# Cross attention of a decoder layer: half of the ones products become GpSimd adds, and the sums and the output product change places

## Chip, cores, metric

One core of one Trainium2 chip. The metric is the device time of one execution in microseconds; the kernel before takes 1295.29 us (median of three runs, 1294.16 to 1297.6). Names of engines: TensorE is PE in the profile, DVE is VectorE, ACT is ScalarE, POOL is GpSimd, SP is the engine that issues most DMAs.

## The reference, cut to what matters

A batch of 16 sequences of 256 tokens of width 256 passes a self attention block with 16 heads (called stage A below), a cross attention block with 8 heads (stages B and D) and a routed feed forward with 8 experts (stage C and the last part of the program). Each works on the normalised rows and is added to its input. The change touches the cross attention:

```python
Q = (query @ Wq).reshape(B, Sq, 8, 32); K, V likewise from ctx
scores = jnp.einsum('bqhd,bkhd->bhqk', Q, K) / sqrt(32)
attn1 = jax.nn.softmax(scores, axis=-1)
attn2 = jax.nn.softmax(scores - 1.0, axis=-1)
attn = attn1 - sigmoid(lambda_param) * attn2
attn_out = jnp.einsum('bhqk,bkhd->bqhd', attn, V).reshape(B, Sq, 256) @ Wo
q_enh = layer_norm(query + attn_out, ln1_g, ln1_b)
ffn = relu(q_enh @ ffn_w1 + ffn_b1) @ ffn_w2 + ffn_b2
return layer_norm(q_enh + ffn, ln2_g, ln2_b)
```

Both softmaxes are the same function (a constant drops out), so the kernel computes one and scales Wo by 1 - sigmoid(lambda).

## The kernel before

**Stages and turns.** The program is a pipeline over batches, written out by hand. A turn works on several batches at once: P reads and normalises a batch, A is its self attention one turn later, B the cross attention's attention part another turn later, D its feed forward, C the rows for the routing. PHASES lists the turns: 0 (P), 1 (PA), 2 (PAB), 3 (PABD), then a loop of 12 turns with all stages (phase 4, the main loop), turn 16 (ABDC), 17 (BDC), 18 (DC), 19 (C). Sixteen turns have stage B, fifteen of them also stage A. After the turns come the routing and the experts, which the change does not touch.

**Order.** Each engine runs its own program in order; semaphores tie them together. In the middle of a turn TensorE, ACT and DVE walk the same list, PLAN. ("score", "A", heads) is the score products of some heads on TensorE, their exponential on ACT (L857) and, for stage A, a product with a bias table on DVE (L1358, which reads a_p and eb, both in SBUF). ("weigh", "A" or "B", n) multiplies the exponentials of four heads by the values on TensorE. ("out", "D", n) is an eighth of D's second feed forward product. ("norm", st, n) divides by the softmax sums on DVE.

**The cross attention's weights.** b_p holds the exponentials, transposed: 128 keys on the partitions, by head (six slots), by key half (T = 2, so 256 keys), by 256 queries. weigh B n (L1716 to 1729) takes four heads, 0 to 3 or 4 to 7. For each key half it runs one block of value products (b_v against b_p) into the left half of a PSUM bank, and one block of ones products into the right half, which gives the softmax sums. A block has one product for each of the four heads, side by side in columns of the array; each product is two records in the trace. So a block is eight records, and weigh B n is four blocks: values, ones, values, ones. Its last instruction raises b_p_used. On that wait ACT (before it writes a slot of b_p again), SP (which then loads w11_low over b_p, for the next turn) and DVE's normalising.

**The end of a turn on TensorE.** After PLAN: A.wo (the output product of A, which waits for a_rec, the end of DVE's norm A 1), out 6, B.wo (rows_out of the cross attention, which waits until DVE has normalised B 0 and B 1), A.z (transposes of A's rows), out 7, A.h0 to A.h3 (A's hidden layer, a split product with a high and a low part), A.out, which reads the hidden layer's high part (ACT) and its rest (DVE, L1177). DVE after norm A 0, A 1, B 0, B 1: the sum with A.wo (L1368), the sum with B.wo (L1375, b_q), the low part of A.z (L1179), statistics, and then the rests of the hidden layer between other steps.

**ACT at the end of a turn.** After the last exponentials: the copy x1_keep (L867), which first waits for x1_kept2, then two scalings of c_x2 (L874), then the copy of A.z (L883), on which A.h0 waits.

**GpSimd in a turn.** The rests of the k part of A (L1019), then for D two adds (L1028, L1030) and x1_keep2 = x1_keep + a vector (L1034), which raises x1_kept2. Then it waits for a_ms (ACT's squares behind A.z) and goes through a_rz, an add (L1043) and small norms, to the end of the turn.

## Time and profile before

| | before |
|---|---|
| median of three runs | 1295.29 us |
| span of the profiled execution | 1292.8 us |
| TensorE busy | 1185.8 us (92%) |
| DVE busy | 845.0 us (65%) |
| ACT busy | 626.6 us (48%) |
| GpSimd busy | 417.6 us (32%) |
| one turn of the main loop | 59.10 us |

The trace is one execution. Times in it are microseconds from its start. The main loop's turns repeat each other, so one of them (560.26 to 619.36) is shown. A turn begins with TensorE's transposes of A's normalised rows. In a timeline a line is a run of equal instructions: its start, the time from the first one's start to the last one's end, the engine, the line of the code (a helper's, for most of TensorE), the operation, and in square brackets the engine's idle time before it and what ended that. A matmul's time holds its way through the array, so a run's end lies somewhat behind the next run's start.

### The profile page before, as it was taken

Reading aid. Unit: us, or ns where it says so; the run is one execution under the profiler, and the core shown is the slowest. Engines: PE = TensorE matmul, PEld = TensorE weight load, DVE = VectorE, ACT = ScalarE, POOL = GpSimd, SP = SyncE. Lnnn points to the kernel's source line nnn. Section 1 sums busy time; section 2 is a strip of 40 time slices with the busy share of each in tenths; the row PEclk is TensorE's granted clock in tenths of the full one; section 3 lists DMA queues with packets and bytes.
Section 4 is the critical chain, followed back from the end, with each engine's and each line's share of the span. In section 5 each row is a group of like instructions: output and inputs, shape, how many; then the busy total and the mean of one; then the engine's idle time right before and its main releaser. Section 6 shows DMA issues by size and latency. Waiting matters only on the chain.

```text
span 1292.8 us, 29943 instructions
## 1 busy us (share of the span) xinstructions
PE 1185.8 (92%) x9698; PEld 945.4 (73%) x9699; DVE 845.0 (65%) x2166; ACT 626.6 (48%) x1296; POOL 417.6 (32%) x711
## 2 busy tenths in 40 slices
PE   5487999999999999999999999999999726999998
PEld 3274778787777878787877778787877614888886
DVE  4727668677777777786777777776865664333332
ACT  3427355564647474655646474746553541222222
POOL 2310314142322314141423223141502413555554
PEclk9598999999999999999999999999999856999999
DMA  8502530303030321303030312213037401222221
GB/s 267 142 1 115 228 115 17 116 16 114 16 114 28 102 81 49 128 18 114 16 114 16 114 39 90 86 44 130 9 115 271 169 33 37 73 70 77 68 77 46
DMA packets 51769, 112.30 MB, mean 87 GB/s; under 512 B 7333, under 2 KB 38863, under 8 KB 44944
## 3 DMA queue, kind: packets, MB, share of 16 engines
q1 hardware_dynamic: 45456, 96.81, 22.0%
q0 software_dynamic: 5616, 14.43, 3.8%
q10 hardware_dynamic: 656, 0.52, 0.1%
q8 instruction: 25, 0.41, 0.1%
q14 instruction: 16, 0.13, 0.0%
HBM read 89.72 MB, written 22.94 MB: 87 GB/s over the span
## 4 chain that ended last, share of the span: by engine, by line
PE 75%; DVE 12%; ACT 5%; issue 5%; POOL 1%; DMA 1%; SPq 0%; DVEq 0%; ACTq 0%; POOLq 0%
PE bank L1601 68%; PE bank L1636 3%; DVE a_p L1358 2%; PE bank L1802 2%; ACT shared L862 2%; PE bank L1983 1%; ACT a_p L857 1%; DVE up_low L1168 1%; PE bank L1950 1%; DVE b_ql L1258 1%; DVE a_split L1285 1%; DVE a_split L1286 1%; DVE a_split L1284 1%; DVE a_ss L1295 1%; POOL shared L975 1%
## 5 line engine op out<-in xcount | busy, mean ns | idle before, releaser
L1601 PE MATMUL bank<-shared 128*128 128x256 f32 (+4 forms) x1728 | 319.1, 375 | 25.0 <-DVE shared L1528 12.2
L1601 PEld LDWEIGHTS bank<-shared 128*128 128x128 f32 (+2 forms) x1728 | 220.1, 166 | 85.5 <-issue 31.3
L1358 DVE TENSOR_TENSOR a_p<-a_p,eb 128x385 f32<-128x385 f32 x256 | 125.9, 555 | 74.2 <-ACT a_p L857 74.2
L1039 POOL TENSOR_SCALAR a_rz<-a_ms 128x2 f32<-128x2 f32 x16 | 3.1, 192 | 405.5 <-ACT a_sq L889 405.5
L857 ACT ACTIVATE a_p<-bank 128x385 f32<-128x385 f32 x256 | 105.1, 503 | 42.7 <-PE bank L1601 42.6
L1564 DVE TENSOR_TENSOR shared<-bank,shared 128x512 f32<-128x512 f32 x39 | 27.0, 691 | 94.1 <-ACT shared L924 94.1
L862 ACT ACTIVATE shared<-bank 128x512 f32<-128x512 f32 x128 | 66.1, 602 | 36.1 <-PE bank L1601 36.1
L1321 DVE TENSOR_REDUCE shared<-bank 128x2 f32<-128x512 f32 x128 | 79.4, 682 | 1.2 <-PE bank L1601 1.2
L1019 POOL TENSOR_TENSOR a_split<-a_sq,a_split 128x256 f16<-128x256 f32 x64 | 42.8, 700 | 103.0 <-ACT a_split L807 103.0
L1601 PE MATMUL bank<-down,shared 128*128 x312 | 73.7, 379 | 0.8 <-ACT shared L926 0.8
L1601 PEld LDWEIGHTS bank<-down,shared 128*128 128x128 f32 x312 | 59.0, 189 | 10.0 <-issue 1.0
L1601 PE MATMUL bank<-a_p,a_v 128*32 128x256 f32 (+1 forms) x1024 | 58.5, 347 | 7.9 <-DVE a_p L1358 6.2
L924 ACT ACTIVATE shared<-bank 128x512 f32<-128x512 f32 x39 | 23.3, 597 | 85.1 <-PE bank L1601 85.1
L1601 PE MATMUL bank<-w_low,a_hT_hi 128*128 128x256 f32 x224 | 62.9, 281 | 0.0
L1601 PE MATMUL bank<-w_hi,a_hT_low 128*128 128x256 f32 x224 | 62.6, 279 | 0.0
L1601 PE MATMUL bank<-w_hi,a_hT_hi 128*128 128x256 f32 x224 | 62.5, 279 | 0.0
L1091 POOL DMA_INDIRECT out_rows<-shared x39 | 39.5, 1013 | 70.6 <-DVE shared L1574 62.9
L975 POOL TENSOR_TENSOR shared<-shared,mhalf 128x2 f32<-128x2 f32 x80 | 58.1, 726 | 12.7 <-POOL shared L1007 6.6
L1601 PE MATMUL bank<-w0qk,a_xnT 128*128 128x512 f32 x128 | 60.0, 612 | 0.7 <-ACT a_xnT L750 0.7
L1601 PE MATMUL bank<-d_qT_hi,w_hi 128*128 128x256 f32 x256 | 58.1, 309 | 1.8 <-DVE d_qT_low L1179 1.8
L895 ACT ACTIVATE a_hT_hi<-bank 128x512 fp32r<-128x512 f32 x56 | 33.6, 599 | 52.8 <-PE bank L1601 52.8
L1601 PE MATMUL bank<-up_hi,m_xhi 128*128 x156 | 53.0, 421 | 0.3 <-issue 0.3
(251 smaller groups left out, 2928.9 us busy)
## 6 DMA issues: line engine op xcount, KB each, us to landing
w_low<-low_w SPq DMA_DIRECT2D x44, 1024.0 KB, 4.8
up<-in_L_ffn_up_w SPq DMA_DIRECT2D x8, 1024.0 KB, 14.4
x_in<-in_x SPq DMA_DIRECT2D x16, 256.0 KB, 2.7
shared<-in_ctx SPq DMA_DIRECT2D x16, 256.0 KB, 3.0
rows_x<-shared SPq DMA_DIRECT2D x16, 256.0 KB, 5.9
rows_skip<-shared SPq DMA_DIRECT2D x16, 256.0 KB, 6.2
down<-in_L_ffn_down_w SPq DMA_DIRECT2D x8, 512.0 KB, 12.4
toep<-a_hT SPq DMA_DIRECT2D x1, 3072.0 KB, 10.2
```

The lines of the kernel that those rows point to most:

```text
L857: nc.scalar.activation(a_p[:, head % NPA], ps[:, 0:SCOLS], ACT.Exp).then_inc(e_sem(f"A.s{head}"), 1)
L862: nc.scalar.activation(b_p[:, head % NPB].rearrange("p t s -> p (t s)"), ps[:], ACT.Exp).then_inc(e_sem(f"B.s{head}"), 1)
L895: nc.scalar.activation(flat(a_hT_hi[:, 2 * n:2 * n + 2]), ps[:], ACT.Relu).then_inc(sig["a_hhi"], 1)
L975: pool.tensor_tensor(out, in_, mhalf[:, 0:out.shape[-1]], ALU.pow).then_inc(sig[name], 1)
L1019: ins = pool.tensor_tensor(a_split[:, t, H0:, slot, :], hat[:, H0:], a_split[:, t, H0:, 0, :], ALU.subtract)
L1091: pool.indirect_dma_start(out=d["out"], out_offset=bass.IndirectOffsetOnAxis(ap=m_token[:, u], axis=0), in_=m_out[:, u], in_offset=None, b ...
L1321: dve.tensor_reduce(b_nm[:, n // 4, :, n % 4, 0:1], ps[:].rearrange("p (m s) -> p m s", s=S), AX_X, ALU.max, negate=True).then_inc(e_sem(f ...
L1358: tt(a_p[:, n_ % NPA], a_p[:, n_ % NPA], eb[:, n_], ALU.mult).then_inc(sig["a_p"], 1)
L1564: tt(m_h[:, u], bank[2 + 2 * u][:], m_sg[:, u], ALU.mult).then_inc(mig[u]["m_h"], 1)
L1601: return mm(out, lhsT=lhsT, rhs=rhs, start=first, stop=last, **kw)
L1636: ins = nc.tensor.transpose(ps[:, c * S + t * P:c * S + (t + 1) * P], x[:, t, c * P:(c + 1) * P], ident[:])
L1802: ins = nc.tensor.transpose(ps[:, g * P:(g + 1) * P], a_split[:, t, h:h + 2].rearrange("p h s d -> p (h s d)"), ident16[:])
```

## The change

weigh B n keeps its two blocks of value products and loses both blocks of ones products; its last instruction raises a new semaphore, b_v_used. GpSimd waits for that and adds, in place, the exponentials of the second key half onto those of the first, in SBUF: for heads 0 to 3 one instruction of 128 x 1024 elements, for heads 4 to 7 two of 128 x 512 (they lie in slots 4, 5, 0, 1). It then raises b_sum. A new step, sums(n), runs one block of ones products over the added half on TensorE after b_sum, and raises b_p_used. sums(0) stands in PLAN ahead of the scores of heads 12 to 15. sums(1) stands behind out 6, where B.wo was, and B.wo goes behind A.h0 (in the turn without A behind out 7). On DVE norm B 1 goes behind the sum with A.wo, and the sum with B.wo behind the low part of A.z. On GpSimd the new adds stand ahead of x1_keep2, with both waits for weigh B. Line numbers shift, as blank lines are dropped; the rest of the diff is that.

```diff
+PLAN += [("sums", "B", 0)]
 PLAN += [a_s(12, 13), a_s(14, 15), ("weigh", "A", 2), ("out", "D", 4), b_s(4, 5, 6, 7), ("weigh", "A", 3)]
-PLAN += [("out", "D", 5), ("weigh", "B", 1), ("norm", "A", 0), ("norm", "A", 1), ("norm", "B", 0), ("norm", "B", 1)]
+PLAN += [("out", "D", 5), ("weigh", "B", 1), ("norm", "A", 0), ("norm", "A", 1), ("norm", "B", 0)]
...
                 after(pool, "b_qb2", dd, 1)
                 pool.tensor_tensor(d_q[:], d_q[:], over_t(vecs[:, B1]), ALU.add).then_inc(sig["b_qb2"], 1)
+            if Bb:
+                for n in range(H1 // GROUP):
+                    after(pool, "b_v_used", b, n + 1)
+                    for slots in ((slice(0, 4),), (slice(4, 6), slice(0, 2)))[n]:
+                        ins = pool.tensor_tensor(b_p[:, slots, 0], b_p[:, slots, 0], b_p[:, slots, 1], ALU.add)
+                    ins.then_inc(sig["b_sum"], 1)
+            if Dd:
                 if Cc:
                     after(pool, "c_x2", c)
                 after(pool, "x1_kept", dd)
...
             if A:
                 ps = full(dve, it, "A.wo")
...
+            if Bb:
+                normalised(it, "B", 1, b_yT)
             if it.first == SPLIT_FROM - 1:
                 low_parts((1,))
+            if A and it.first >= SPLIT_FROM:
+                rest(it, "A.z", a_zT_low[:], a_zT_hi[:], "a_zhi")
             if Bb:
                 ps = full(dve, it, "B.wo")
...
-            if A and it.first >= SPLIT_FROM:
-                rest(it, "A.z", a_zT_low[:], a_zT_hi[:], "a_zhi")
...
                 for kt in range(T):
-                    for half in range(2):
-                        for j in range(GROUP):
-                            h = GROUP * n + j
-                            lhs = ones[:, 0:D1] if half else b_v[:, kt, h * D1:(h + 1) * D1]
-                            ins = product(ps[32 * j:32 * j + 32, half * S:(half + 1) * S], lhs, b_p[:, h % NPB, kt],
-                                          kt == 0 and half == 0, False, skip_group_check=True,
-                                          tile_position=(0, 32 * j))
-                ins.then_inc(sig["b_p_used"], 1)
+                    for j in range(GROUP):
+                        h = GROUP * n + j
+                        ins = product(ps[32 * j:32 * j + 32, 0:S], b_v[:, kt, h * D1:(h + 1) * D1], b_p[:, h % NPB, kt],
+                                      kt == 0, False, skip_group_check=True, tile_position=(0, 32 * j))
+                ins.then_inc(sig["b_v_used"], 1)
+
+        def sums(it, n):
+
+            ps = bank[BANK_OF[f"B.o{n}"]]
+            after(pe, "b_sum", it.batch("B"), n + 1)
+            for j in range(GROUP):
+                h = GROUP * n + j
+                ins = product(ps[32 * j:32 * j + 32, S:], ones[:, 0:D1], b_p[:, h % NPB, 0], False, False,
+                              skip_group_check=True, tile_position=(0, 32 * j))
+            ins.then_inc(sig["b_p_used"], 1)
...
             if Dd:
                 out_eighth(6)
             if Bb:
-                taken(pe, it, "B.o0")
-                taken(pe, it, "B.o1")
-                rows_out(it, "B.wo", b_yT, w1o)
+                sums(it, 1)
             if A:
                 taken(pe, it, "A.wo")
                 transposes(it, "A.z", a_xl)
             if Dd:
                 out_eighth(7)
+
+            def cross_rows():
+                taken(pe, it, "B.o0")
+                taken(pe, it, "B.o1")
+                rows_out(it, "B.wo", b_yT, w1o)
+
+            if Bb and not A:
+                cross_rows()
...
+                    if Bb and n == 0:
+                        cross_rows()
```

## Rows read from the trace of the kernel before

**Rows 1.** Page, part 1: engine, busy us (share of the span), x instructions.
```profile
PE 1185.8 (92%) x9698; PEld 945.4 (73%) x9699; DVE 845.0 (65%) x2166; ACT 626.6 (48%) x1296; POOL 417.6 (32%) x711
```

**Rows 2.** Busy time by window, one turn of the main loop; the next column is its length.
```profile
core 0: us, PE busy (x) PEld busy (x) DVE busy (x) ACT busy (x) POOL busy (x), PEclk, DMA share, GB/s
560.26:619.36 59.10, 58.62 (x543) 46.60 (x542) 45.22 (x116) 33.43 (x72) 17.46 (x35) 1.00 0.20 71
```

**Rows 3.** Table of waits: who waited for whom, us in total, times, longest us.
```profile
ACT a_zT_hi L883 <- PE bank L1636: 78.0, 14, 6.6
```

**Rows 4.** Timeline, TensorE, around weigh B 0: start, length, line, operation.
```profile
589.94 0.64 PE L1601 MATMUL bank<-shared 128*32 128x256 f32 x8
590.40 0.61 PE L1601 MATMUL bank<-shared,ones 128*32 128x256 f32 x8
...
591.81 0.51 PE L1601 MATMUL bank<-a_qk 64*128 64x256 f16 x8
592.43 0.86 PE L1601 MATMUL bank<-a_p,a_v 128*32 128x256 f32 x16
...
594.29 0.51 PE L1601 MATMUL bank<-a_qk 64*128 64x256 f16 x8
```

**Rows 5.** Timeline, DVE, products of heads 4 to 7 and last step before A.wo.
```profile
590.40 1.97 DVE L1358 TENSOR_TENSOR a_p<-a_p,eb 128x385 f32<-128x385 f32 x4 [0.41 <-ACT a_p L857]
...
600.47 0.45 DVE L1218 STREAM_TRANSPOSE a_yT<-shared 128x256 f32<-128x256 f32 x1
```

**Rows 6.** Timeline, TensorE, from weigh B 1 to A.h0.
```profile
600.04 0.64 PE L1601 MATMUL bank<-shared 128*32 128x256 f32 x8 [0.29 <-ACT shared L862]
...
601.90 1.99 PE L1601 MATMUL bank<-w0o,a_yT 128*128 128x256 f32 x8
603.73 2.75 PE L1601 MATMUL bank<-shared 128*128 128x256 f32 x12
606.32 0.60 PE L1636 MATMUL bank<-ident,a_xl 128*128 128x128 f32 x4
...
607.67 0.50 PE L1601 MATMUL bank<-a_zT_hi,w_hi 128*128 128x256 f32 x2
```

**Rows 7.** Timeline, ACT, from the last exponential to the copy of A.z.
```profile
599.85 0.64 ACT L867 COPY shared<-shared 128x512 f32<-128x512 f32 x1
600.36 1.12 ACT L874 ACTIVATE shared<-shared 128x256 f32<-128x256 f32 x2
606.96 0.59 ACT L883 CAST a_zT_hi<-bank 128x512 fp32r<-128x512 f32 x1 [5.49 <-PE bank L1636]
```

**Rows 8.** GpSimd's idle stretch (timeline), and its adds grouped by line and shape.
```profile
608.54 0.19 POOL L1039 TENSOR_SCALAR a_rz<-a_ms 128x2 f32<-128x2 f32 x1 [25.40 <-ACT a_sq L889]
...
L1028 POOL TENSOR_TENSOR shared<-shared 128x512 f32<-128x512 f32 x16 | 20.7, 1294 | 47.4 <-DVE a_split L1338 47.4
...
L970 POOL TENSOR_TENSOR shared<-shared 128x256 f32<-128x256 f32 x1 | 0.7, 724 | 4.8 <-DMA shared<-in_L_ffn_scale 4.8
```

**Rows 9.** GpSimd add beside DVE instructions (two timelines), and all of line 1330.
```profile
1029.87 1.30 POOL L1028 TENSOR_TENSOR shared<-shared 128x512 f32<-128x512 f32 x1
...
1029.95 2.91 DVE L1330 SCALAR_TENSOR_TENSOR shared<-shared 128x256 f32<-128x256 f32 x2 [1.62 <-POOL shared L1003]
...
L1330 DVE SCALAR_TENSOR_TENSOR shared<-shared x32: 472/475/1501, 222.1 to 1046.8; 128x256 f32<-128x256 f32 x32
```

**Rows 10.** Busy time by window, two sparse stretches and what followed; PEclk after POOL.
```profile
107.20:111.00 3.80, 1.53 (x22) 1.02 (x19) 1.47 (x2) 3.67 (x7) 0.00 (x0) 0.97 0.56 236
1011.30:1016.60 5.30, 0.70 (x5) 0.49 (x5) 2.73 (x8) 1.84 (x2) 0.93 (x2) 0.88 0.90 340
1018.00:1020.00 2.00, 2.00 (x11) 2.00 (x11) 1.13 (x3) 2.00 (x2) 0.75 (x2) 0.50 0.00 0
1022.00:1024.00 2.00, 2.00 (x19) 2.00 (x18) 2.00 (x3) 1.26 (x4) 1.92 (x2) 0.97 0.00 0
```

**Rows 11.** Timeline, TensorE, turn 17: B.wo and out 7.
```profile
1008.45 2.83 PE L1601 MATMUL bank<-shared 128*128 128x256 f32 x12 [0.72 <-issue]
```

More of the change, by code:

```diff
@@ L439, in _build @@
         "b_loaded": 16, "b_stats": T, "b_mv": T, "b_norm": 2, "x1_kept": 1, "x1_kept2": 1, "b_xl": T, "b_hi": 2,
-        "b_p_used": H1 // GROUP, "b_rec": 3 * C, "b_stats2": T, "b_mv2": T, "b_norm2": 2, "b_q": T, "b_qb2": 2, "d_qhi": 1,
+        "b_v_used": H1 // GROUP, "b_sum": H1 // GROUP, "b_p_used": H1 // GROUP, "b_rec": 3 * C, "b_stats2": T, "b_mv2": T, "b_norm2": 2, "b_q": T, "b_qb2": 2, "d_qhi": 1,
         "c_stats": T, "c_mv": T, "c_norm": 2, "c_gain": T, "c_x2": T, "c_stats2": T,
@@ L1860, in turn @@
                     weigh(it, st, n)
+                if what == "sums":
+                    sums(it, n)
                 if what == "out":
```

## Prediction

> **What bounds the kernel now.** I read the page's busy shares first: TensorE is busy 92% of the span, and no other engine over 65% [rows 1]. The busy time of one stretch shows it sharper: a turn of the main loop takes 59.10 us, and TensorE is busy for 58.62 of them, at the full granted clock [rows 2]. There are 12 such turns (phase 4), and the turns before and after (3 and 16) look alike. So in a turn only 0.5 us is TensorE's waiting: matmul time taken away could be gained in full, but any new wait on TensorE is lost in full, as there is hardly a gap that could take it. The table of waits then shows who has room: ACT waits up to 6.6 us for TensorE before it copies A.z (the transposed rows of stage A), 78 us in all [rows 3], and GpSimd stands idle for 25.40 us of a turn before a_rz [rows 8]. GpSimd's idle stretch is where the adds are put; ACT's wait is the cover of another step (below).
>
> **What is removed.** In weigh B, value blocks and ones blocks alternate, eight records each, and a block begins 0.43 us after the one before [rows 4]. Of four ones blocks in a turn two go: 2 x 0.43 = 0.87 us a turn. With 16 turns that have stage B this is 13.9 us, if all of it is on the path.
>
> **The first add, and where the gain of weigh B 0 goes.** weigh B 0 gets 0.87 us shorter (the second ones block goes, the first is moved to the step "sums"). What stands behind it are scores of A and weigh A 1. weigh A 1 starts at 592.43 [rows 4], right after DVE's four products of heads 4 to 7, which begin at 590.40 and take 1.97 us, to 592.37 [rows 5]. So DVE sets that start, and the 0.87 us turns into a TensorE wait: nothing is gained here.
>
> GpSimd adds 128 x 1024 elements in one instruction. No such shape is in the trace; 256 elements take 0.72 us and 512 take 1.29 [rows 8], so I extend that line: 1.29 + 2 x 0.57 = 2.43 us (bounds 2.3, the slope alone, and 2.6, 1.29 twice). It can start when the values are through, 589.94 + 0.43 + 0.64 = 591.0. GpSimd alone would be done at 593.6, before TensorE wants the sums at 594.2; by that count it is hidden.
>
> But DVE is then in the middle of its products, each of which reads two operands from SBUF. What such an instruction does beside a GpSimd add shows in one place: at 1029.87 GpSimd starts a 1.30 us add, at 1029.95 DVE starts two instructions with two SBUF operands, and they take 2.91 us together, the slowest of that line 1501 ns where the median is 475 [rows 9]. DVE stood still until the add was over. So I take the add to hold up DVE for nearly its whole length: it is let in when the product of head 5 ends (about 591.3), and heads 6 and 7 come 2.3 us later. weigh A 1 then starts at 594.7. Bounds: 0 (DVE is not held) and 2.6. I take 2.3, as the row with the same pair of engines shows a hold of 1.0 us or more for an add of half the length. If instead GpSimd has to wait for all products, TensorE waits about as long at "sums", so the order of the two engines matters little.
>
> The Trainium skill, SBUF — State Buffer, "Who interferes with whom", states this as a rule: a DVE instruction with two SBUF inputs and a GpSimd instruction that reads SBUF shut each other out, and the one that issues first keeps the port to its end. It speaks against this change, and the trace agrees (1501 beside 475 ns).
>
> sums(0) itself adds one block ahead of the scores of heads 12 to 15: 0.43 us. Those scores were at 594.29 [rows 4] and come 2.3 + 0.43 = **2.7 us** later, and everything of the turn that depends on them with them: the last exponentials, weigh B 1 (600.04) and DVE's normalising.
>
> **The second add and GpSimd's moved step.** weigh B 1 is 0.87 us shorter too. A.wo stood at 601.90, as DVE's last transpose for it ended at 600.92 [rows 5, 6] and TensorE was done at 600.04 + 4 x 0.43 = 601.76; now both end at 2.7 after 600.92, so A.wo is only 1.85 late: here the block that left is gained. Behind it, two GpSimd adds of 512 (1.24 us pitch and 1.29, 2.5 us) start at about 600.04 + 2.7 + 0.43 + 0.64 = 603.8 and end at 606.4. DVE reads PSUM or one operand then, so I charge no hold. TensorE needs 1.83 us for A.wo and 0.86 for out 6 (12 records in 2.6 us [rows 6]), until 606.4, so sums(1) waits hardly 0.1.
>
> The costly part is the order on GpSimd. The x1_keep2 add (L1034, 512 elements, so 1.29 us) used to run right behind D's two adds, ahead of GpSimd's idle stretch, and is now queued **behind** both waits for weigh B. On ACT, the copy x1_keep (L867) waits for it, and behind that copy stand two scalings (L874) and the copy of A.z (L883), on which A.h0 waits. So: second adds done 606.4, x1_keep2 607.7, L867 0.6 us, L874 1.1 us, L883 0.6 us [rows 7], all in order: A.z copied at 610.05, A.h0 at 610.15. Before, L867 ran at 599.85 and ACT waited 5.49 us for A.z [rows 7]; that cover is used up. A.h0 stood at 607.67 [rows 6]: it is 2.5 us late, and TensorE, done with sums(1), A.z (0.44) and out 7 (0.86) at 608.3, waits some 1.8 us.
>
> **B.wo moved behind A.h0.** It was eight records of 0.216 us, 1.73 us, ahead of A.z, where TensorE now waits anyway; behind A.h0 it delays A.h1 and all after it: 2.5 + 1.73 = 4.25 us late. (With no wait at A.z the move would cost nothing.) DVE's sum of B.wo, its statistics and the rests of the hidden layer behind them come later as well, and A.out reads those rests. DVE has 13.9 us of idle time in a turn [rows 2]; I take 0.35 us for it, between 0 and the 1.73 us of the move itself. GpSimd's norms and ACT's a_xl follow, but TensorE reaches the next turn's transposes 4.6 us later too, so they keep their lead. SP's load of w11_low waits for the sums now; it is wanted only in the next turn, 20 us on, and DVE, which waits for the two row stores queued behind it, does so only near the end of the turn: nothing.
>
> A turn: 2.7 - 0.87 + 0.65 (more wait at A.h0) + 1.73 + 0.35 = **4.6 us**.
>
> **The clock.** The new wait before weigh A 1 leaves TensorE with two small score groups, 0.44 us of work, between 591.0 and 594.7. In a stretch with 1.53 us busy of 3.80 the granted clock fell right at its end (mean 0.97), and in one with 0.70 busy of 5.30 as well (0.88); 1018 to 1020 then shows 0.50, the lower of the two levels (1.2 GHz) [rows 10]. Our stretch is emptier than the first, but in both cases the emptiness was also spread otherwise. In the second case a mean of 0.88 over 5.30 us puts the fall 1.3 us before the end, at 1015.3, and 0.97 in 1022 to 1024 puts the rise at 1022.1: 6.7 us, which at half speed lose 3.3 us where TensorE is the bound. So a turn pays between 0 and 3.3; I take 1.2, as the fall depends on where the wait lies and the rows show both.
>
> **The sum**, on the profiled execution (span 1292.8): turns 3 to 16, 14 x 4.6 = 64.4. Turn 2 has no stage D, so no x1_keep2 and no ACT wait: 2.6 (the hold and the blocks 0.85 at A.z, and B.wo behind it). Turn 17 has no stage A: TensorE waits for each add, 1.25 us at the first (out 3 covers half of it), and at the second for 2.5 us of adds, sums and normalising where before it waited 0.72 [rows 11]: 3.5 together. Clock: 15 x 1.2 = 18. In all 88.5: span 1381. The median shown is 2.5 us over this span, so 1384.
>
> **Rivals.** (1) DVE is not held. Speaks for it: only two instructions of that kind meet a long add in this trace. Then the wait of ACT for x1_keep2 still stands, a turn costs 0.43 - 0.87 + 0.6 + 1.73 + 0.35 = 2.2, no clock is lost: 14 x 2.2 + 0.3 + 3.5 = 35, 1330 us. (2) The clock falls in every turn and stays down as long as in [rows 10]: 15 x 3.3 instead of 18, 1416 us. (3) The other side: the removed blocks are gained and the adds are hidden, 1295.3 - 13.9 = 1281 us. Its place is L867: if the adds and x1_keep2 are through before A.z is transposed, nothing new waits. That needs GpSimd's three instructions (3.8 us by rows) within about 2 us, and no hold of DVE. That 16 adds of 512 elements have a mean of 1294 ns [rows 8] speaks against it. (4) The costs and the gain cancel, within 0.3%: needs (1) with half of ACT's chain hidden.
>
> **How the numbers follow.** Forecast (hold, ACT's wait, the clock falling in part of the turns, 1360 to 1402) 0.60; (1) 0.13; (2) 0.17; (3) 0.06; (4) 0.04. The range, 1325 to 1405, takes in the forecast, (1) and about half of (2). Slower by over 0.3%, about what a measurement of this kernel can tell from no change: 0.90; within: 0.04; faster: 0.06.
>
> **What would show it.** In the profile after: L1358 with a slowest instruction of about 2.9 us, once a turn; TensorE waiting for DVE before weigh A 1 by over 2 us; L867 released by GpSimd, no longer free to run; TensorE waiting for L883 before A.h0 by 1.5 to 2 us; slices of the granted clock under 9 in the main loop. A slowest L1358 near 0.5 us (four take 1.97 now) proves the hold wrong, an L883 that still waits for TensorE proves the GpSimd order harmless, and a clock of 1.00 in a steady turn takes 18 us off.

## The result and the profile after

The changed kernel takes **1395.9 us** (median of 4 runs, 1394.2 to 1400.9) where the kernel before took 1296.4 beside it: 1.077 times as long, interval 1.075 to 1.080. The forecast was 1384, range 1325 to 1405. The profiled execution has a span of 1393.9 us, 101.1 over the 1292.8 of before.

Part 1 of the page after, and from its part 2 the granted clock in 40 slices:

```profile
PE 1217.2 (87%) x9442; PEld 945.3 (68%) x9443; DVE 875.5 (63%) x2166; ACT 625.1 (45%) x1296; POOL 495.0 (36%) x759
...
PEclk9589999999999999999999999999999975999999
```

TensorE is busy for longer than before (1217.2 us, 1185.8 in [rows 1]) although it runs 256 records fewer: part of its work was done at the lower clock. The slices hardly show that. One is 35 us long, and a few microseconds at half speed still round to 9.

Busy time by window, after, from one a_rz of GpSimd to the next (columns as in [rows 2]):

```profile
203.32:266.79 63.47, 58.81 (x526) 45.90 (x526) 46.90 (x116) 33.31 (x72) 22.28 (x38) 1.00 0.19 64
266.79:333.58 66.79, 61.63 (x525) 46.81 (x526) 47.24 (x116) 33.31 (x72) 22.11 (x38) 0.95 0.18 64
597.24:662.85 65.61, 60.45 (x525) 46.54 (x526) 47.21 (x116) 33.31 (x72) 22.13 (x39) 0.97 0.19 65
```

A turn took 59.1 us before [rows 2]. The first of these windows, the end of turn 3 and most of turn 4, is the only steady one at a clock of 1.00, although weigh A 1 waits 2.66 us in it too. Of the 12 that follow, up to turn 16, eight are like the last row (0.97, 65.5 to 65.7 us) and four like the middle one (0.95, 66.7 to 66.8). Their mean is 65.99, 6.9 over before: 12 x 6.9 = 83 of the 101 us. The rest: 8.4 in the two windows ahead of them, 2.8 in turn 2, 1.5 ahead of it and 5.4 behind the last. The 1.5 lies where stage B has not begun: from the start to the first a_rz the profiled executions of this case take between 68.9 and 71.7 us, so it can't be put down to the change.

GpSimd, after (timeline; the three adds that matter here):

```profile
641.76 2.41 POOL L960 TENSOR_TENSOR shared<-shared 128x1024 f32<-128x1024 f32 x1 [9.32 <-PE bank L1525]
656.00 2.50 POOL L960 TENSOR_TENSOR shared<-shared 128x512 f32<-128x512 f32 x2 [11.83 <-PE bank L1525]
658.45 1.28 POOL L966 TENSOR_TENSOR shared<-shared 128x512 f32<-128x512 f32 x1
```

DVE in the same turn (timeline), and all products of the line L1284, which was L1358 (shortest, median and longest in ns):

```profile
640.94 6.00 DVE L1284 TENSOR_TENSOR a_p<-a_p,eb 128x385 f32<-128x385 f32 x8 [0.41 <-ACT a_p L788]
...
656.28 0.45 DVE L1153 STREAM_TRANSPOSE shared<-shared 128x256 f32<-128x256 f32 x1
656.76 0.42 DVE L1155 TENSOR_TENSOR shared<-bank,shared 128x256 f32<-128x256 f32 x1
...
665.79 0.69 DVE L1305 TENSOR_TENSOR shared<-bank,shared 128x512 f32<-128x512 f32 x1 [3.15 <-PE bank L1525]
...
672.00 0.69 DVE L1104 SCALAR_TENSOR_TENSOR a_hT_low<-bank,a_hT_hi 128x512 fp32r<-128x512 f32 x1 [0.21 <-DVE shared L1328]
```

```profile
L1284 DVE TENSOR_TENSOR a_p<-a_p,eb x256: 545/552/2702, 48.1 to 1047.3; 128x385 f32<-128x385 f32 x128
```

The first add takes 2.41 us, and once a turn a product that normally takes 0.55 us takes 2.70: DVE stands still for 2.15 us, nearly as long as the add lasts. The eight products of heads 4 to 11 take 6.00 us, twice the 1.97 of four [rows 5] and 2.06 more. Beside the second adds (656.00 to 658.50) DVE's steps read PSUM or one operand of SBUF, and keep their lengths of 0.45 and 0.42.

TensorE, after, from weigh A 1 to the next turn (timeline):

```profile
645.11 1.51 PE L1525 MATMUL bank<-a_p,a_v 128*32 128x256 f32 x16 [2.66 <-DVE a_p L1284]
646.55 2.01 PE L1525 MATMUL bank<-shared 128*128 128x256 f32 x4
648.49 0.64 PE L1525 MATMUL bank<-shared,ones 128*32 128x256 f32 x8
649.06 0.51 PE L1525 MATMUL bank<-a_qk 64*128 64x256 f16 x8
...
654.71 1.07 PE L1525 MATMUL bank<-shared 128*32 128x256 f32 x16 [0.28 <-ACT shared L793]
655.73 1.99 PE L1525 MATMUL bank<-w0o,a_yT 128*128 128x256 f32 x8
...
661.97 0.50 PE L1525 MATMUL bank<-a_zT_hi,w_hi 128*128 128x256 f32 x2 [1.33 <-ACT a_zT_hi L814]
...
663.75 1.89 PE L1525 MATMUL bank<-shared 128*128 128x256 f32 x8
665.29 0.59 PE L1525 MATMUL bank<-a_zT_hi,w_hi 128*128 128x256 f32 x2
...
669.74 0.28 PE L1525 MATMUL bank<-w_hi,a_hT_hi 128*128 128x256 f32 x1
...
672.75 0.39 PE L1525 MATMUL bank<-w_hi,a_hT_hi 128*128 128x256 f32 x1 [0.53 <-DVE a_hT_low L1104]
...
676.38 0.60 PE L1559 MATMUL bank<-ident,a_xl 128*128 128x128 f32 x4
```

Row by row, against before, with the scores of heads 4 to 7 laid over each other (589.50 before, 640.04 after, so 50.54 is taken off): weigh A 1 is 2.14 late (592.43 in [rows 4]) behind a wait of 2.66 for DVE. The scores of heads 12 to 15 are 4.23 late: weigh A 1 and out 3 together take 3.38 (645.11 to 648.49), before 1.86 (592.43 to 594.29 in [rows 4]), which is 1.52 for the lower clock; and sums(0) adds 0.57. weigh B 1 is 4.13 late; it takes 1.02 to A.wo, before 1.86 [rows 6], so A.wo is only 3.29 late; A.h0 3.76, behind a wait of 1.33; the next turn's first transposes 6.48 (619.36 is the end of the turn in [rows 2]).

ACT at the end of the turn (timeline), and two rows of the table of waits, all after:

```profile
659.76 0.62 ACT L798 COPY shared<-shared 128x512 f32<-128x512 f32 x1 [5.10 <-POOL shared L966]
660.29 1.09 ACT L805 ACTIVATE shared<-shared 128x256 f32<-128x256 f32 x2
661.28 0.56 ACT L814 CAST a_zT_hi<-bank 128x512 fp32r<-128x512 f32 x1
```

```profile
ACT shared L798 <- POOL shared L966: 76.5, 15, 5.1
...
PE bank L1525 <- DVE a_hT_low L1104: 6.3, 12, 0.5
```

The copy x1_keep (L798, was L867 in [rows 7]) now waits 5.10 us for GpSimd's x1_keep2 add (L966), and then ACT runs its three steps without a pause up to A.z's copy (L814). Before, it was ACT that waited for TensorE there, 78 us in all [rows 3]. The last row is new: TensorE waits for the rest of the hidden layer, once in each of the 12 turns of the main loop.

### The profile page after: what moved, and what is told of

Its sections match the earlier page's. It is cut to its first block, busy times and chain, and to the rows that moved or that the text cites. A ratio compares the mean times of both kernels' runs of the same rounds, so it can differ in the third digit from the quotient of the medians.

```text
span 1393.9 us, 29503 instructions
## 1 busy us (share of the span) xinstructions
PE 1217.2 (87%) x9442; PEld 945.3 (68%) x9443; DVE 875.5 (63%) x2166; ACT 625.1 (45%) x1296; POOL 495.0 (36%) x759
## 4 chain that ended last, share of the span: by engine, by line
PE 61%; DVE 16%; issue 10%; ACT 6%; POOL 4%; DMA 1%; DVEq 1%; ACTq 0%; SPq 0%; POOLq 0%
PE bank L1525 55%; PE bank L1559 2%; DVE a_p L1284 2%; POOL shared L960 2%; PE bank L1730 2%; ACT shared L793 2%; DVE a_hT_low L1104 2%; PE bank L1919 1%; POOL shared L966 1%; ACT shared L805 1%; DVE shared L1118 1%; ACT a_p L788 1%; DVE up_low L1096 1%; PE bank L1886 1%; DVEq L154 1%
## 5 line engine op out<-in xcount | busy, mean ns | idle before, releaser
L1525 PE MATMUL bank<-shared 128*128 128x256 f32 (+4 forms) x1728 | 328.8, 383 | 24.5 <-DVE shared L1455 12.2
L1525 PEld LDWEIGHTS bank<-shared 128*128 128x128 f32 (+2 forms) x1728 | 226.5, 171 | 88.6 <-issue 33.6
L1284 DVE TENSOR_TENSOR a_p<-a_p,eb 128x385 f32<-128x385 f32 x256 | 156.6, 678 | 105.1 <-ACT a_p L788 105.0
L960 POOL TENSOR_TENSOR shared<-shared 128x512 f32<-128x512 f32 (+1 forms) x48 | 79.2, 1665 | 343.4 <-PE bank L1525 343.4
L1525 PE MATMUL bank<-a_p,a_v 128*32 128x256 f32 (+1 forms) x1024 | 64.5, 375 | 43.8 <-DVE a_p L1284 43.8
L1525 PEld LDWEIGHTS bank<-a_p,a_v 128*32 128x32 f32 x1024 | 29.6, 120 | 71.1 <-DVE a_p L1284 43.3
L1525 PE MATMUL bank<-a_zT_hi,w_hi 128*128 128x256 f32 x224 | 48.7, 299 | 17.5 <-ACT a_zT_hi L814 17.1
L901 POOL TENSOR_TENSOR shared<-shared,mhalf 128x2 f32<-128x2 f32 x80 | 58.0, 725 | 13.9 <-POOL shared L932 7.9
## 6 DMA issues: line engine op xcount, KB each, us to landing
up<-in_L_ffn_up_w SPq DMA_DIRECT2D x8, 1024.0 KB, 13.9
```

The lines of the kernel that those rows point to most:

```text
L901: pool.tensor_tensor(out, in_, mhalf[:, 0:out.shape[-1]], ALU.pow).then_inc(sig[name], 1)
L960: ins = pool.tensor_tensor(b_p[:, slots, 0], b_p[:, slots, 0], b_p[:, slots, 1], ALU.add)
L1284: tt(a_p[:, n_ % NPA], a_p[:, n_ % NPA], eb[:, n_], ALU.mult).then_inc(sig["a_p"], 1)
L1525: return mm(out, lhsT=lhsT, rhs=rhs, start=first, stop=last, **kw)
```

## The experiments

All are edits of the changed kernel. The last two columns go by the 12 windows from one a_rz to the next, from the end of turn 4 to most of turn 16. The kernel before stands at 59.07 there, at full clock.

| run | us | ratio to before (95%) | mean of 12 turns | turns with a clock below 1.00 |
|---|---|---|---|---|
| the change | 1395.9 | 1.075 to 1.080 | 65.99 | 12, four of them at 0.95 |
| e2_tiny_add | 1336.8 | 1.028 to 1.034 | 61.99 | 0 |
| e3_out3_first | 1356.2 | 1.043 to 1.051 | 63.12 | 0 |
| e4_split_add | 1374.3 | 1.057 to 1.062 | 64.27 | 10 |
| e1_keep2_first | 1372.0 | 1.055 to 1.062 | 64.08 | 9 |
| e5_wo_first | 1366.5 | 1.049 to 1.055 | 63.70 | 12, four of them at 0.95 |
| e6_tiny_keep | 1319.0 | 1.014 to 1.020 | 60.81 | 0 |
| e7_all | 1335.6 | 1.025 to 1.031 | 61.33 | 5 |
| e8_second_only | 1316.0 | 1.011 to 1.016 | 60.27 | 0 |
| e9_stats_early | 1377.8 | 1.058 to 1.064 | 64.61 | 11 |
| e12_second_stats | 1304.5 | 1.003 to 1.007 | 59.37 | 0 |
| e10_second_wo | 1302.9 | 1.001 to 1.004 | 59.13 | 0 |
| e11_second_wo_stats | 1302.2 | 1.000 to 1.004 | 59.14 | 0 |

**The hold, taken away.** GpSimd keeps its instruction, its wait and its place, but the first add covers 8 of 256 queries.

```diff
-  ins = pool.tensor_tensor(b_p[:, slots, 0], b_p[:, slots, 0], b_p[:, slots, 1], ALU.add)
+  q = slice(0, 8) if n == 0 else slice(0, S)
+  ins = pool.tensor_tensor(b_p[:, slots, 0, q], b_p[:, slots, 0, q], b_p[:, slots, 1, q], ALU.add)
```

> One cost taken away: the first add covers only 8 of the 256 queries (32 elements a partition instead of 1024), so the sums of heads 0 to 3 lack the second key half for the other queries; all waits and semaphores stay. My theory: the long add holds up DVE's products (one of 2.7 us a turn, 2.14 us late at weigh A 1), and the wait that this makes on TensorE lets the granted clock fall (2.1 to 3.3 us a turn). Both go: the slowest product is below 0.8 us, TensorE's clock is 1.00 in every turn of the main loop, and 15 x 4.5 = 67 us go: about 1329 us. Rival 1: the wait at weigh A 1 comes from the order of TensorE's work and not from the add: unchanged, 1396. Rival 2: the hold goes but the clock falls elsewhere all the same: 15 x 2.1 = 32 us off, 1364.

The products (the same line, one further down here):

```profile
L1285 DVE TENSOR_TENSOR a_p<-a_p,eb x256: 545/553/610, 47.7 to 988.6; 128x385 f32<-128x385 f32 x128
```

No product is held, no turn loses clock, and a turn is 4.0 us shorter. That is the hold and what the clock lost through it: 2.1 and 1.9, by the rows above and the sum below. At 59 us for the whole kernel the two together are the largest cause. The run came out 8 us above what was expected, as a turn gains 4.0 us and not 4.5.

**The same add in four pieces.** This asks whether DVE gets in between.

```diff
-  for slots in ((slice(0, 4),), (slice(4, 6), slice(0, 2)))[n]:
+  for slots in ((slice(0, 1), slice(1, 2), slice(2, 3), slice(3, 4)), (slice(4, 6), slice(0, 2)))[n]:
```

> The first add in four instructions of one head each (256 elements, 0.72 us as one row of the kernel before has it) instead of one of 1024. My theory: the two engines shut each other out instruction by instruction, so DVE gets its products in between; heads 6 and 7 are late by two short adds, 1.3 us instead of 2.1, no product takes over 1.4 us, and the clock falls in fewer turns; sums(0) may then wait for the last part. Between 10 and 45 us off: 1350 to 1386. Rival: GpSimd runs its four instructions back to back and DVE stands for all of them, 4 x 0.72 = 2.9 us: 14 x 0.4 = 6 us slower, about 1402, with a product of over 3 us.

GpSimd's adds, the products of the line, and TensorE's weigh A 1, in this kernel:

```profile
632.44 3.80 POOL L960 TENSOR_TENSOR shared<-shared 128x256 f32<-128x256 f32 x4 [9.33 <-PE bank L1525]
```

```profile
L1284 DVE TENSOR_TENSOR a_p<-a_p,eb x256: 545/554/1087, 49.2 to 1026.7; 128x385 f32<-128x385 f32 x128
```

```profile
634.71 0.86 PE L1525 MATMUL bank<-a_p,a_v 128*32 128x256 f32 x16 [1.57 <-DVE a_p L1284]
```

The two engines take turns: the four adds take 3.80 us instead of 2.41, the longest product 1.09 instead of 2.70, and weigh A 1 waits 1.57. The products of heads 4 to 7 are through sooner, but all eight still take 5.98 us. A turn is 1.7 us shorter, and 10 of 12 still lose clock. Splitting shares the hold out and does not remove it.

**The same hold, with work in front of it.** out 3 stands ahead of weigh A 1.

```diff
-  a_s(10, 11), ("weigh", "A", 1), ("out", "D", 3)]
+  a_s(10, 11), ("out", "D", 3), ("weigh", "A", 1)]
```

> The clock told apart from the hold: out 3 of stage D goes ahead of weigh A 1, into the stretch where TensorE waits 2.66 us for DVE. The hold itself stays (slowest product 2.7 us). My theory: the wait shrinks by the 1.0 us of out 3, to about 1.6 us, and with less idle time the clock keeps its upper level in most turns: 14 x (1.0 + 2.4) = 48 us off, 1348 us, and 1.00 as the mean clock of a steady turn. Rival: the clock falls as before, as the stretch is still too empty: only 14 us off, 1382 us, with a clock of 0.95 to 0.97.

TensorE (timeline), then two turns by window, in this kernel:

```profile
622.93 1.13 PE L1525 MATMUL bank<-shared 128*128 128x256 f32 x4
625.67 0.86 PE L1525 MATMUL bank<-a_p,a_v 128*32 128x256 f32 x16 [1.61 <-DVE a_p L1284]
```

```profile
198.31:262.16 63.85, 60.24 (x526) 46.53 (x526) 47.05 (x116) 33.33 (x72) 22.28 (x38) 0.97 0.19 66
...
577.81:640.90 63.09, 58.81 (x525) 45.91 (x526) 47.25 (x116) 33.33 (x72) 22.13 (x38) 1.00 0.18 67
```

The product held longest still takes 2710 ns, and out 3 fills 1.1 us of the wait. The granted clock stays at 1.00 in all 12 windows; in turn 4, just ahead of them (the first row by window), it fell once, behind the same wait of 1.61 us. A turn gains 2.87: 1.0 from the cover, and 1.9 that can only be the clock, since everything behind it waits as before (A.h0 1.3 us, the rest of the hidden layer 0.5). The run came out 8 us above what was expected.

**The order on GpSimd.** x1_keep2 ahead of both adds, as it was before the change.

```diff
-            if Bb:
-                for n in range(H1 // GROUP):
-                    after(pool, "b_v_used", b, n + 1)
...
             if Dd:
...
                 pool.tensor_tensor(x1_keep2[:], x1_keep[:], over_t(vecs[:, B2]), ALU.add).then_inc(sig["x1_kept2"], 1)
+            if Bb:
+                for n in range(H1 // GROUP):
+                    after(pool, "b_v_used", b, n + 1)
...
```

> One part undone: GpSimd's x1_keep2 add stands ahead of both adds of exponentials again, as in the kernel before. My theory: ACT's copy x1_keep (L798 of the changed kernel) waits only for this; 5.1 us a turn of ACT's wait go, A.z is copied as soon as it is transposed, and A.h0 starts when out 7 is through, 1.3 us earlier than in the changed kernel. 14 turns have stages A, B and D: 14 x 1.3 = 18 to 20 us off, about 1376 us. Rival: B.wo's place behind A.h0 and the sums decide, ACT's wait is hidden behind them: unchanged, 1396 us.

Two turns by window, and who waits for whom at A.z's copy:

```profile
587.32:650.25 62.93, 58.83 (x524) 45.86 (x524) 47.15 (x117) 33.32 (x72) 22.20 (x38) 1.00 0.19 66
650.25:714.73 64.48, 60.35 (x524) 46.56 (x524) 47.14 (x117) 33.31 (x72) 22.24 (x39) 0.97 0.19 66
```

```profile
ACT a_zT_hi L814 <- PE bank L1559: 52.4, 14, 4.7
```

ACT waits for TensorE again, as in [rows 3], and TensorE's wait at A.h0 is gone. The two rows also price the clock: 64.48 beside 62.93, so 1.55 us for a turn in which it falls once. A turn is 1.9 us shorter on the mean. The order by itself is worth 1.2 of them, by the two runs at full clock that differ in it alone (61.99 and 60.81 in the table); the rest is the clock, which here fell in 9 turns and in none of them to 0.95. Why it fell less often is open.

**B.wo behind out 7**, ahead of A.h0, in all turns.

```diff
-            if Bb and not A:
+            if Bb:
                 cross_rows()
...
-                    if Bb and n == 0:
-                        cross_rows()
```

> One move undone in part: B.wo goes ahead of A.h0 (behind out 7), where TensorE waits 1.33 us for ACT's copy of A.z, all else as in the changed kernel. My theory: B.wo (1.6 us) then fills that wait, A.h1 starts 0.75 us earlier, and DVE's sum of B.wo, its statistics and the rests of the hidden layer come 2.9 us earlier, so the waits of A.out for those rests (about 1.2 us a turn in the changed kernel) go: 15 x 1.9 = 28 us off, 1368 us. Rival: A.h0 is pushed back by as much as is gained, and the rests were not late because of B.wo: unchanged, 1396 us.

A turn is 2.3 us shorter. TensorE fills the wait for A.z's copy with B.wo, and its wait for the hidden layer's rest is gone from the table as well.

**Two and three at once.** e6 takes the hold away (the first add on 8 queries again) and puts x1_keep2 first, the two diffs above together:

> Two costs taken away together: the first add covers 8 of 256 queries (the sums of heads 0 to 3 are not complete), and x1_keep2 stands ahead of both adds. What is left is the second add, sums, B.wo behind A.h0 and DVE's order. My theory: the costs add up, the run with the short add took 1336.8 us and the order of GpSimd was worth 1.4 us a turn without a change of the clock: 1336.8 - 14 x 1.4 = 1317 us, a steady turn of 60.6 us; the 1.5 us over the turn before are the late rests of the hidden layer. Rival: without the hold ACT's wait was hidden: 1337 us.

A turn of 60.81, 1.2 less than with the hold alone taken away, and the run came within 2 us of the sum of the two parts. This also tells what the change is worth with its two large costs gone: it is still slower than before.

e7 keeps the full add and makes the three reorderings together (x1_keep2 first, out 3 ahead of weigh A 1, B.wo ahead of A.h0), with the three diffs above:

> All three mends that leave the computation whole: x1_keep2 ahead of the adds, out 3 ahead of weigh A 1, B.wo ahead of A.h0. My theory: the run with out 3 moved took 1356 us with the clock up; 14 x 1.4 us go with x1_keep2, and some 0.8 us a turn with B.wo, whose place costs 0.4 and saves the 1.2 of the late rests: about 1324 us, a steady turn of 61 us, still slower than before as the hold of 2.1 us stays. Rival: it comes down to the kernel before, 1296 us, if the hold is hidden behind out 3 after all.

Here the expectation missed by 12 us. A turn without a fall is 60.78, but five of twelve are at 0.97 and 62.1: the clock fell again at weigh A 1, although out 3 stands in the same place as in the run with out 3 alone moved. The wait is the same in the turns with a fall and in those without; TensorE's weigh A 1 in one of each, first without, then with:

```profile
494.59 0.86 PE L1525 MATMUL bank<-a_p,a_v 128*32 128x256 f32 x16 [1.60 <-DVE a_p L1284]
...
555.38 1.51 PE L1525 MATMUL bank<-a_p,a_v 128*32 128x256 f32 x16 [1.61 <-DVE a_p L1284]
```

The five falls are 6.6 us of the miss. The window with most of turn 2, where the clock was lower as well, is 71.1 us long here and 64.7 with out 3 alone moved. Why the clock fell in nearly every second turn is open.

**Only the second add.** Heads 0 to 3 keep both ones blocks, GpSimd adds only for heads 4 to 7, x1_keep2 is first, B.wo stays behind A.h0.

```diff
-PLAN += [("sums", "B", 0)]
...
-                for n in range(H1 // GROUP):
-                    after(pool, "b_v_used", b, n + 1)
-                    for slots in ((slice(0, 4),), (slice(4, 6), slice(0, 2)))[n]:
+                after(pool, "b_v_used", b, 1)
+                for slots in (slice(4, 6), slice(0, 2)):
...
-                    for j in range(GROUP):
-                        h = GROUP * n + j
+                    for half in range(2 if n == 0 else 1):
+                        for j in range(GROUP):
+                            h = GROUP * n + j
+                            lhs = ones[:, 0:D1] if half else b_v[:, kt, h * D1:(h + 1) * D1]
...
```

> One part of the change alone: heads 0 to 3 keep both ones blocks in weigh B 0 as before, only heads 4 to 7 are added on GpSimd; x1_keep2 ahead of the adds; B.wo behind A.h0 as in the changed kernel. My theory: no hold, as DVE has no two-operand product then, clock 1.00; one ones block (0.43 us) is gained a turn, and the late rests of the hidden layer cost about 1.2: a steady turn of 59.8 us, about 1306 us. Rival 1: the rests fit when nothing else is late, and the 0.43 us are gained: 15 x 0.43 = 6 us, 1290 us. Rival 2: the second add holds DVE too (a product over 1 us): over 1320 us.

1316 and not 1306: 1.2 us a turn were left. Its table of waits has TensorE waiting for the hidden layer's rest 12 times, 0.5 us each, once a turn in the main loop; the window from turn 3 to turn 4, in which it doesn't, was 59.66, beside 60.28. So what was left seemed to lie in those rests, that is on DVE. The next two runs test it.

**DVE's order.** The statistics of the next rows go ahead of B.wo's sum, where DVE is idle.

```diff
+            if "P" in it.stages:
+                p = it.batch("P")
+                after(dve, "a_loaded", p)
+                stats(x_in, a_st, a_mv, "a_stats", "a_mv", p)
             if Bb:
                 ps = full(dve, it, "B.wo")
...
-            if "P" in it.stages:
-                p = it.batch("P")
-                after(dve, "a_loaded", p)
-                stats(x_in, a_st, a_mv, "a_stats", "a_mv", p)
```

On the changed kernel:

> The changed kernel, with one edit on DVE's queue: the statistics of the next batch's rows (x_in, four instructions, 1.1 us) stand ahead of B.wo's sum, where DVE is idle for 3.15 us, in place of behind it. Theory: the last 1.0 us by which a turn grew past A.h1 is DVE's queue: B.wo's sum starts at 665.79 only, and the statistics and rests behind it pile up until the last rest of the hidden layer, for which TensorE waits 0.53 us and loses a little more. Then the last rest comes at about 671.6 instead of 672.7 and a turn is 0.6 to 0.7 us shorter: 14 x 0.65 = 9, 1387 us, and TensorE's wait for L1104 is gone. Rival: that piece is the clock's or B.wo's own, not DVE's order: 1394 to 1397 us, and the wait stays.

TensorE, A.h0 and the next turn's transposes, in this kernel:

```profile
651.57 0.50 PE L1525 MATMUL bank<-a_zT_hi,w_hi 128*128 128x256 f32 x2 [1.34 <-ACT a_zT_hi L814]
...
665.06 0.60 PE L1559 MATMUL bank<-ident,a_xl 128*128 128x128 f32 x4
```

13.49 us from one to the other, where the change has 661.97 to 676.38, 14.41. The wait for the rest is gone. The kernel gained 18 us and not 9: 0.92 x 12 = 11 from DVE's queue, and the turns with a clock of 0.95 are gone too, for a reason that stays open.

With only the second add:

> Only the second add, x1_keep2 first, B.wo behind A.h0 as in the change, and the statistics of x_in ahead of B.wo's sum on DVE. Without the last edit it took 1316 us. Theory: the late place of B.wo costs only through DVE's queue (TensorE has the same work in either order), so clearing that queue gives the same as moving B.wo: 60.28 - 0.65 = 59.6 a turn, 1307 us. Rival: the place costs by itself, 1313 to 1316 us.

A turn takes 59.37 us, 0.9 less than without the edit, and B.wo is still behind A.h0. So its late place costs little by itself there (0.2 us beside the version that follows); it costs through the queue of DVE behind its sum.

**The best version found.** Only the second add, x1_keep2 first, B.wo ahead of A.h0; then the same with the statistics early. Both are put together from the diffs above.

> Only the second add (heads 4 to 7), heads 0 to 3 with both ones blocks as before the change, x1_keep2 ahead of the add, and now B.wo behind out 7 and ahead of A.h0. With B.wo behind A.h0 it took 1316 us, a steady turn 60.28. Theory: what is left over the 59.24 of the kernel before is B.wo's place: DVE's sum of it starts 4 us late and the rests behind it hold TensorE for 0.6 us; norm B 1 ends at 619.8, so B.wo waits about 0.35 where A.h0 waited 0.27 for its low part. A turn 59.7, 1316 - 14 x 0.6 = 1308 us. Rival: the place is of no weight once x1_keep2 is out of the way: 1316. Second rival: the removed block shows in full and a turn is 58.9: 1296 us or less.

> As the one above (only the second add, x1_keep2 first, B.wo ahead of A.h0), and the statistics of x_in ahead of B.wo's sum on DVE. Theory: DVE is out of the way by then already, so this adds nothing: within 3 us of the one above. Rival: DVE's rests still bind, then 0.5 us a turn more: 7 us less than the one above, at about 1300 us.

One turn by window, and TensorE from weigh B 1 to B.wo (timeline), without the statistics moved:

```profile
555.97:615.11 59.14, 58.37 (x534) 46.08 (x533) 45.22 (x117) 33.43 (x72) 19.87 (x38) 1.00 0.22 71
```

```profile
608.43 1.07 PE L1523 MATMUL bank<-shared 128*32 128x256 f32 x16 [0.29 <-ACT shared L792]
609.43 1.99 PE L1523 MATMUL bank<-w0o,a_yT 128*128 128x256 f32 x8
...
612.26 0.64 PE L1523 MATMUL bank<-shared,ones 128*32 128x256 f32 x8
612.83 0.66 PE L1557 MATMUL bank<-ident,a_xl 128*128 128x128 f32 x4
...
614.65 1.99 PE L1523 MATMUL bank<-shared 128*128 128x256 f32 x8 [0.29 <-DVE shared L1153]
```

TensorE waits for GpSimd nowhere in the turn, and for ACT only where it did before, and the turn is 59.14, close to the 59.07 of before. It shows where the removed block goes. weigh B 1 is 1.00 long instead of 1.86 [rows 6], so 0.86 is gained; the one ones block that is left takes 0.57 by itself (612.26 to 612.83), more than the 0.43 of a block inside weigh B; and B.wo waits 0.29 for the normalising, which now ends later: 0.86 - 0.57 - 0.29 = 0. What is left of the difference (1.001 to 1.004) lies ahead of the main loop and behind it: of the 10.8 us by which the two spans differ, 6.3 and 3.9. Of the 6.3, 2.6 lie where stage B has not begun, and the profiled execution was the slowest of its twelve (1305.3 us, median 1302.9); the turn shows the change better than the span. Without the statistics moved the kernel came out 5 us below what was expected: 1.1 us a turn went with B.wo's place, and not 0.6. The statistics changed nothing here, as expected. No version that was run beats the kernel before.

## Why the prediction was right or wrong

**The hold: right.** DVE stood still for nearly the length of the add: 2.3 predicted, weigh A 1 is 2.14 late; the add 2.43 by the extended line, 2.41 measured. Rival 1 (not held) falls with the longest product of 2.70 us and with the run on 8 queries. The Trainium skill, SBUF — State Buffer, "Who interferes with whom", adds that a DVE instruction with at most one SBUF input, outside the modes in which it uses both of its port pairs, doesn't contend with GpSimd; the trace agrees, in the unchanged 0.45 and 0.42 us of DVE's steps beside the second adds. Two small slips of the prediction's arithmetic changed nothing: 591.0 + 2.43 is 593.4 and not 593.6, and from 1015.3 to 1022.1 it is 6.8 us and not 6.7.

**sums(0) and the block removed from weigh B 0: right, slightly short.** 0.57 instead of 0.43, and nothing is gained ahead of weigh A 1, as DVE sets its start.

**GpSimd's queue, and ACT behind it: right.** L798 waits for L966, and A.h0 would be 3.76 - 1.52 = 2.24 late without the clock, 2.5 predicted. TensorE's wait is 1.33 and not 1.8.

**B.wo behind A.h0: the mechanism right.** 1.54 instead of 1.73.

**The first step that failed: "DVE has 13.9 us of idle time in a turn [rows 2]; I take 0.35 us for it, between 0 and the 1.73 us of the move itself".** The term was mis-sized. A.out takes 6.64 us (669.74 to 676.38) and took 5.64 before, so this term is 1.0, and the two runs with the statistics moved give 0.9 of it back. Idle time of the whole turn was the wrong cover to name. DVE's idle time lies ahead of B.wo's sum, 3.15 us of it, and behind the sum its steps stand with no more than a gap of 0.21 up to the rest that A.out reads. That order of DVE's steps could be read in the timeline of before. The sum with B.wo and the start of A.out there (timelines):

```profile
606.64 0.69 DVE L1375 TENSOR_TENSOR shared<-bank,shared 128x512 f32<-128x512 f32 x1 [2.01 <-PE bank L1601]
...
613.72 0.28 PE L1601 MATMUL bank<-w_hi,a_hT_hi 128*128 128x256 f32 x1
```

**The second: "So a turn pays between 0 and 3.3; I take 1.2, as the fall depends on where the wait lies and the rows show both".** The mechanism was right and the size short. By window, after, one turn of eight (three rows) and one of four:

```profile
644.00:645.00 1.00, 0.00 (x0) 0.00 (x0) 1.00 (x3) 0.00 (x0) 0.17 (x1) 0.97 0.00 0
645.00:648.00 3.00, 2.89 (x20) 1.77 (x20) 1.93 (x5) 0.00 (x0) 0.00 (x0) 0.50 0.00 0
648.00:649.00 1.00, 1.00 (x10) 0.16 (x8) 0.00 (x0) 0.00 (x0) 0.00 (x0) 0.82 0.00 0
709.00:710.00 1.00, 0.00 (x0) 0.00 (x0) 1.00 (x1) 0.18 (x1) 0.76 (x1) 0.90 0.00 0
710.00:716.00 6.00, 5.30 (x40) 2.45 (x44) 2.53 (x6) 0.22 (x1) 0.00 (x0) 0.50 0.00 0
716.00:718.00 2.00, 2.00 (x20) 1.11 (x20) 1.70 (x4) 1.42 (x4) 0.00 (x0) 0.84 0.48 90
```

The granted clock falls to 0.50, the lower of its two levels, within the wait at weigh A 1, and comes back 3.4 us later in the one and 6.8 us later in the other. A turn pays 1.52 for the first (by TensorE's rows above; 1.55 by the two turns with x1_keep2 first), and as the turns of the second kind are 1.2 longer still, 2.7 for those: with eight turns of the first kind and four of the second, by their lengths, (8 x 1.52 + 4 x 2.7) / 12 = 1.9. I had set the price between its ends because the fall could miss; it missed in none of the 12, and only in turn 4, ahead of them.

**The sum.** A steady turn: 2.24 to A.h0, 1.54 for B.wo, 0.18 in the hidden layer, 1.0 in A.out make 4.96, where 4.6 was predicted, and 1.9 for the clock, not 1.2: 6.9 and not 5.8. Over 12 turns this is 13.4 us more than predicted. The two windows ahead of these twelve were counted as two such turns, but at the turn ends in them (of turns 2 and 3) TensorE doesn't wait for a rest, and in the second the clock didn't fall: 8.4 and not 11.6, 3.2 us less. Turn 2 with what is ahead of it cost 4.3, where 2.6 and 1.2 for the clock were predicted, and what follows the last window 5.4, where turn 17 was put at 3.5: 2.4 more. 13.4 - 3.2 + 2.4 = 12.6, the difference of 101.1 and 88.5. The total missed by less than the steady turns alone, as turn 4, in which the clock didn't fall, and the waits missing at the turn ends ahead of it gave 3.2 back; the prediction had no reason for that, so this part is luck. And 1.5 of the 4.3 is the start, which the change doesn't touch.

**The other rivals.** Rival 2 (the clock falls in every turn) describes what happened in the main loop from its second turn on; its price of 3.3 was nearer to that of the rarer, long fall, and 1396 lies between the forecast and its 1416. Rival 4 needed rival 1 and falls with it. Rival 3 named L867 as its place, and the run with x1_keep2 first shows that this place was worth 24 us, part of it through the clock, but not the whole: with the hold taken away as well the kernel still takes 1319 us. Of the signs named ahead, one was useless: no slice of the clock in the main loop reads under 9; only finer windows show the falls.

## What to carry to other kernels

An add that is moved to an idle GpSimd is not hidden when DVE is busy with two operands in SBUF (2.15 us lost here beside an add of 2.41): look at what DVE does at that moment, not at GpSimd's idle time. Removed matmuls are a gain only where TensorE is not waiting next, so ask for each block what stands behind it; and a step put ahead of another on a queue (x1_keep2 behind two waits, B.wo's sum ahead of the hidden layer's rests) is priced by the gaps between it and the next wanted step, not by the idle time of a turn. A wait on a busy TensorE may cost its length and nearly as much again at the lower clock (2.14 and 1.9 us here).

## What was not expected of the hardware

A wait's length alone did not decide whether the clock fell. With a wait of 1.57 us (the add in four pieces) it fell in 10 of 12 turns. With 1.61 us behind out 3 it fell in none of the 12, but in turn 4 ahead of them, and in five of 12 with the three reorderings together. With the full add and 2.66 us it fell in all 12 in the change, but not in turn 4, and in 9 of 12 with only x1_keep2 moved, where that wait is the same. What tells these turns apart was not tried. And four short adds alternate with DVE's products instead of locking them out one after the other, for the same total time.
